# Window attention on one core: the query from fp32 products of unsplit columns, and two of three weighted values summed on GpSimd ahead of the transposes

### What is the reference?

```python
q = split(rmsnorm(x_tokens, gamma_q) @ Wq.T)
kn = rmsnorm(ctx, gamma_kv)
k = split(kn @ Wk.T)
v = split(kn @ Wv.T)
mask = (jnp.abs(ctx_pos - ctx_index_per_token[:, :, None]) <= 1)[:, None]
scores = jnp.einsum('bhqd,bhkd->bhqk', q, k) / math.sqrt(hd)
w = jnp.square(jax.nn.relu(scores))
w = jnp.where(mask, w, 0.0)
denom = jnp.maximum(w.sum(-1, keepdims=True), EPS_DEN)
out = jnp.einsum('bhqk,bhkd->bhqd', w / denom, v)
out = out.transpose(0, 2, 1, 3).reshape(B, T, D)
return x_tokens + out @ Wo.T
```

### What does the change do?

The query is no longer made from split operands. ScalarE scales the query weights by gamma into fp32 (in the space of `idx_bc`), and TensorE multiplies the columns as they were loaded: four fp32 products a pair in place of twelve fp32r ones. The high and low parts of the columns and of the query weights are not made. Columns have four slots, two of them in free space of `c_rows`, and a slot is loaded again once its query is done. On GpSimd a step now has the residual first, then the weighing, then a sum of the first and second weighted window; the transposes of pairs 0 to 13 take that sum and the third window, eight in place of twelve. The last two pairs keep twelve.

```diff
--- before.py
+++ after.py
@@ -183,6 +183,12 @@
         first_cT = cT[:, 0, :].rearrange("p (k r) -> p k r", k=KC)
         cT_sq = c_rows[:, :, :].rearrange("p u d -> p (u d)")[:, 0:B * KC * ROWS].rearrange(
             "p (u k r) -> p u k r", u=B, k=KC)
+
+
+        xT_more = c_rows[:, :, :].rearrange("p u d -> p (u d)")[:, B * KC * ROWS:B * KC * ROWS + 4 * KC * P].rearrange(
+            "p (u s k t) -> p u s k t", u=2, s=2, k=KC)
+        pair_cols = (xT[:, 0], xT[:, 1], xT_more[:, 0], xT_more[:, 1])
+        wq_scaled = idx_bc[:, :].bitcast(F32).rearrange("p (k n) -> p k n", k=KC)
 
         k_ps = pb("k_ps", [P, 2, 512])
         v_ps = pb("v_ps", [P, 2, 512])
@@ -261,8 +267,9 @@
         first_k_low = sem("first_k_low")
         first_v_ready = sem("first_v_ready")
         first_v_high = sem("first_v_high")
-        cols_high = sem("cols_high")
-        cols_split = sem("cols_split")
+        cols_loaded = (xT_loaded[0], xT_loaded[1], sem("cols_loaded2"), sem("cols_loaded3"))
+        wq_ready = sem("wq_ready")
+        weighed = sem("weighed")
         q_done = sem("q_done")
         pair_q = sem("pair_q")
         tile_k = sem("tile_k")
@@ -387,17 +394,19 @@
                     sp.dma_start(out[g // 2][:, 2 * (g % 2):2 * (g % 2) + 2, :],
                                  x_sb[:, 2 * g:2 * g + 2, :]).then_inc(stored, 16)
 
-                for g in range(2):
-                    sp.wait_ge(cols_split, g + 1)
-                    load_columns(g + 2)
+                def load_pair(g):
+                    sp.dma_start(pair_cols[g % 4], x_cols[g // 2, g % 2]).then_inc(cols_loaded[g % 4], 16)
+
+                for g in range(2, 4):
+                    load_pair(g)
                 for g in range(NP):
                     u = {0: 1, 1: None}[g] if g < 2 else made_in(g - 1)
                     if u is not None:
                         sp.wait_ge(hi_ready, u + 1)
                         place_table(u, u)
                     if g + 4 < NP:
-                        sp.wait_ge(cols_split, g + 3)
-                        load_columns(g + 4)
+                        sp.wait_ge(q_done, g + 1)
+                        load_pair(g + 4)
                     if g % 2 == 0 and g // 2 + 1 < B:
                         load_rows(g // 2 + 1)
                     if g >= 4:
@@ -488,16 +497,10 @@
             def near():
                 def square_context(first, end, loaded):
                     pool.wait_ge(loaded, 16)
+                    pool.wait_ge(cT_squared, 1)
                     nc.gpsimd.tensor_tensor(cT_sq[:, first:end, :, :].rearrange("p u k r -> p (u k r)"),
                                             cT[:, first:end, :].rearrange("p u n -> p (u n)"),
                                             cT[:, first:end, :].rearrange("p u n -> p (u n)"), ALU.mult).then_inc(cT_squared, 1)
-
-                def columns_low(g):
-                    pool.wait_ge(cols_high, g + 1)
-                    nc.gpsimd.tensor_tensor(xT_hl[:, g % 2, 1].rearrange("p s k t -> p (s k t)"),
-                                            xT[:, g % 2].rearrange("p s k t -> p (s k t)"),
-                                            xT_hl[:, g % 2, 0].rearrange("p s k t -> p (s k t)").bitcast(F32),
-                                            ALU.subtract).then_inc(cols_split, 1)
 
                 def weigh(g):
                     pool.wait_ge(tile_v_copied, 2 * g + 2)
@@ -507,7 +510,14 @@
                     nc.gpsimd.tensor_tensor(
                         wv[:, g % 2, :].rearrange("p (a d) -> p a d", d=HD),
                         v_sb[:, g % 2, :].rearrange("p (a d) -> p a d", d=HD),
-                        w_sb[:, g % 2, :].unsqueeze(2).to_broadcast([P, 2 * WIN * H, HD]), ALU.mult).then_inc(pair_wv, 1)
+                        w_sb[:, g % 2, :].unsqueeze(2).to_broadcast([P, 2 * WIN * H, HD]),
+                        ALU.mult).then_inc(weighed, 1)
+
+                def add_windows(g):
+                    pool.wait_ge(weighed, g + 1)
+                    tiles = wv[:, g % 2, :].rearrange("p (s j d) -> p s j d", s=2, j=WIN)
+                    nc.gpsimd.tensor_tensor(tiles[:, :, 0, :], tiles[:, :, 0, :], tiles[:, :, 1, :],
+                                            ALU.add).then_inc(pair_wv, 1)
 
                 def weigh_prior(s):
                     n = WIN * D
@@ -536,20 +546,18 @@
                     rows = x_sb[:, 2 * g:2 * g + 2, :].rearrange("p i d -> p (i d)")
                     nc.gpsimd.tensor_tensor(rows, o_sb[:, g % 2, :], rows, ALU.add).then_inc(pair_res, 1)
 
-                columns_low(0)
                 square_context(AHEAD, B, ctx_loaded)
-                columns_low(1)
                 split_wo()
                 for g in range(NP):
-                    if g + 2 < NP:
-                        columns_low(g + 2)
+                    if 3 <= g < NP - 1:
+                        residual(g - 3)
                     if g == NP - 1:
                         weigh_prior(0).then_inc(prior_wv, 1)
                         weigh_prior(1).then_inc(pair_wv, 1)
+                        residual(g - 3)
                     elif g >= 1:
                         weigh(g - 1)
-                    if g >= 3:
-                        residual(g - 3)
+                        add_windows(g - 1)
                 weigh_last()
                 residual(NP - 3)
 
@@ -653,12 +661,12 @@
                                          scale=first_rms[:, j:j + 1]).then_inc(
                         hi_ready if j == WIN - 1 else first_v_high, 1)
 
-                def columns_high(g):
-                    act.wait_ge(xT_loaded[g % 2], 16 * (g // 2 + 1))
-                    if g >= 2:
-                        act.wait_ge(q_done, g - 1)
-                    nc.scalar.activation(xT_hl[:, g % 2, 0].rearrange("p s k t -> p (s k t)"),
-                                         xT[:, g % 2].rearrange("p s k t -> p (s k t)"), ACT.Copy).then_inc(cols_high, 1)
+                def scale_wq():
+                    act.wait_ge(wq_here, 16)
+                    act.wait_ge(wkv_here, 32)
+                    for k in range(KC):
+                        nc.scalar.activation(wq_scaled[:, k, :], wq_raw[:, k, :], ACT.Copy,
+                                             scale=gq_sb[:, k:k + 1]).then_inc(wq_ready, 1)
 
                 def make_onehot(b):
                     bank = k_ps[:, 1, :] if b == 0 else kv_ps[:, :]
@@ -742,8 +750,7 @@
                 wkv_hi(0)
                 wkv_hi(1)
                 context_root_square(0, slice(0, AHEAD))
-                columns_high(0)
-                wq_hi()
+                scale_wq()
                 spread_rows()
                 spread_columns(0)
                 for j in range(WIN):
@@ -751,11 +758,9 @@
                 make_onehot(0)
                 query_copy(0)
 
-                columns_high(1)
                 first_values_high(0)
                 context_high(1)
                 first_values_high(1)
-                columns_high(2)
                 first_values_high(2)
                 square_tokens(0, 0)
                 square_tokens(0, 1)
@@ -765,7 +770,6 @@
                 rectify(0)
                 values_copy(0, 0)
 
-                columns_high(3)
                 make_onehot(1)
                 values_copy(0, 1)
                 ctx_sqrt(1, slice(AHEAD, B))
@@ -778,7 +782,6 @@
                 context_root_square(1, slice(AHEAD, B))
                 values_copy(1, 1)
 
-                columns_high(4)
                 values_copy(2, 0)
                 square_tokens(2, 0)
                 attention_high(0)
@@ -792,8 +795,6 @@
 
                 for g in range(3, NP):
                     copy_out(g - 3)
-                    if g + 2 < NP:
-                        columns_high(g + 2)
                     values_copy(g, 0)
                     square_tokens(g, 0)
                     attention_high(g - 2)
@@ -1106,10 +1107,8 @@
                 wkv_low(1)
                 for step in norms[1:]:
                     step()
-                wq_low(0)
                 dve.wait_ge(shifted, 1)
                 nc.vector.tensor_copy(first_rms[:, :], shifted_ps).then_inc(first_rms_ready, 1)
-                wq_low(1)
                 for j in range(WIN):
                     first_keys_low(j)
 
@@ -1374,13 +1373,15 @@
                     project(kv_ps[0:ROWS, :], cT_hl, wkv_hl).then_inc(kv_ready, 1)
 
                 def query(g):
-                    pe.wait_ge(cols_split, g + 1)
+                    pe.wait_ge(cols_loaded[g % 4], 16 * (g // 4 + 1))
                     if g >= 1:
                         pe.wait_ge(pair_q, g)
                     if g >= 2:
                         pe.wait_ge(pair_w, g - 1)
                     for s in range(2):
-                        last = project(q_ps[:, s * D:(s + 1) * D], xT_hl[:, g % 2, :, s], wq_hl)
+                        for k in range(KC):
+                            last = nc.tensor.matmul(q_ps[:, s * D:(s + 1) * D], pair_cols[g % 4][:, s, k, :],
```

(9 more changed lines are left out.)

### Where does the old version spend its time?

How to read it: one execution, slowest core, us unless ns; L and a number is a source line. 1 busy time by engine, 2 the same in 40 slices (tenths; PEclk the granted TensorE clock), 3 DMA queues, 4 the chain that set the end, 5 groups by cost and what they waited for, 6 DMA issues and landing times.

```text
span 130.5 us, 2801 instructions
## 1 busy us (share of the span) xinstructions
PE 118.9 (91%) x920; PEld 112.3 (86%) x920; DVE 102.6 (79%) x190; ACT 99.1 (76%) x242; POOL 86.9 (67%) x62
## 2 busy tenths in 40 slices
PE   0989998979899999999999999999999999997970
PEld 0879887957798998999899999999999999995870
DVE  3672599779959697989798979896989797899660
ACT  4476797687999888988898889887988898682500
POOL 5007075384729496789678968896889894949800
PEclk9999999999999999999999999999999999999997
DMA  3993213880666189782885288518794112020233
GB/s 59 298 365 110 78 20 116 204 311 2 245 160 162 46 209 294 198 222 74 267 209 181 48 293 205 181 48 306 195 264 167 41 39 80 5 80 0 80 148 111
DMA packets 11093, 19.98 MB, mean 153 GB/s; under 512 B 1712, under 2 KB 2992, under 8 KB 11072
## 3 DMA queue, kind: packets, MB, share of 16 engines
q1 hardware_dynamic: 10752, 19.31, 48.7%
q10 hardware_dynamic: 320, 0.43, 1.2%
HBM read 10.03 MB, written 4.19 MB: 109 GB/s over the span
## 4 chain that ended last, share of the span: by engine, by line
PE 75%; DVE 12%; DMA 4%; issue 3%; ACT 2%; SPq 1%; DVEq 0%; ACTq 0%
PE q_ps L1338 16%; PE o_ps L1338 16%; PE a_ps L1415 12%; PE k_ps L1388 8%; PE v_ps L1388 7%; PE kv_ps L1338 7%; DMA o_sb<-wkv 4%; DVE score L1054 3%; DVE prod L1046 2%; PE kv_ps L1367 1%; PE a_ps L1355 1%; PE k_ps L1415 1%; DVE table L991 1%; PE o_ps L1347 1%; ACT wkv_hl L607 1%
## 5 line engine op out<-in xcount | busy, mean ns | idle before, releaser
L507 POOL TENSOR_TENSOR wv<-v_sb,w_sb 128x1536 f32<-128x1536 f32 x14 | 39.5, 2820 | 3.9 <-DVE w_sb L1036 1.9
L497 POOL TENSOR_TENSOR xT_hl<-xT,xT_hl 128x512 fp32r<-128x512 f32 x16 | 20.6, 1286 | 30.0 <-ACT xT_hl L660 30.0
L1046 DVE TENSOR_TENSOR prod<-k_ps,q_sb 128x768 f32<-128x768 f32 x32 | 30.6, 957 | 8.5 <-PE k_ps L1388 5.4
L691 ACT ACTIVATE v_sb<-v_ps 128x768 f32<-128x768 f32 x31 | 25.2, 813 | 2.7 <-PE v_ps L1388 2.4
L1054 DVE TENSOR_REDUCE score<-prod 128x96 f32<-128x1536 f32 x15 | 26.2, 1744 | 0.0
L1338 PE MATMUL q_ps<-wq_hl,xT_hl 128*128 128x256 f32 x192 | 26.1, 284 | 0.1
L1338 PEld LDWEIGHTS q_ps<-wq_hl,xT_hl 128*128 128x128 f32 x192 | 24.5, 188 | 0.8 <-DVE wq_hl L960 0.4
L1338 PE MATMUL o_ps<-wo_hl,aT_hl 128*128 128x256 f32 x180 | 24.4, 284 | 0.5 <-DVE aT_hl L1066 0.5
L1338 PEld LDWEIGHTS o_ps<-wo_hl,aT_hl 128*128 128x128 f32 x180 | 22.9, 188 | 1.3 <-issue 0.7
L1415 PE MATMUL a_ps<-ident,wv 128*128 128x128 f32 x168 | 20.6, 273 | 0.0
L1415 PEld LDWEIGHTS a_ps<-ident,wv 128*128 128x128 f32 x168 | 18.7, 140 | 0.0
(11 more groups left out here) (123 smaller groups left out, 153.5 us busy)
## 6 DMA issues: line engine op xcount, KB each, us to landing
xT<-x_cols SPq DMA_DIRECT2D x16, 256.0 KB, 3.0
x_sb<-x_rows SPq DMA_DIRECT2D x8, 512.0 KB, 4.1
out<-x_sb SPq DMA_DIRECT2D x15, 256.0 KB, 3.2
table<-kv_hi SPq DMA_DIRECT2D x21, 128.0 KB, 2.4
table<-kv_lo SPq DMA_DIRECT2D x21, 128.0 KB, 2.4
o_sb<-wkv SPq DMA_DIRECT2D x1, 512.0 KB, 4.9
cT<-ctx_cols SPq DMA_DIRECT2D x1, 396.0 KB, 7.0
v_sb<-wq ACTq DMA_DIRECT2D x1, 256.0 KB, 3.5
```

The lines of the kernel that those rows point to most:

```text
L497: nc.gpsimd.tensor_tensor(xT_hl[:, g % 2, 1].rearrange("p s k t -> p (s k t)"), xT[:, g % 2].rearrange("p s k t -> p (s k t)"), xT_hl[:, g ...
L507: nc.gpsimd.tensor_tensor(wv[:, g % 2, :].rearrange("p (a d) -> p a d", d=HD), v_sb[:, g % 2, :].rearrange("p (a d) -> p a d", d=HD), w_sb ...
L691: nc.scalar.activation(v_sb[:, g % 2, s * n:(s + 1) * n], v_win[:, 0:n], ACT.Copy).then_inc(tile_v_copied, 1)
L1046: nc.vector.tensor_tensor(prod[:, s, :].rearrange("p (j d) -> p j d", j=WIN), k_win[:, 0:WIN * D].rearrange("p (j d) -> p j d", j=WIN), q_ ...
```

### How long did it take before?

| | |
|---|---|
| time, median of 3 | 132.73 us (132.44 to 132.88) |
| the profiled execution | 132.29 us, span 130.5 us |
| TensorE matmul busy | 118.9 us, 91% |
| TensorE weight load busy | 112.3 us, 86% |
| VectorE busy | 102.6 us, 79% |
| ScalarE busy | 99.1 us, 76% |
| GpSimd busy | 86.9 us, 67% |
| granted TensorE clock, mean | 0.993 |

### What did the forecast say?

The prediction took TensorE to bound the kernel where the change acts; its terms summed to +1.7 us, on 132.7 us 134.4, less 0.2 for the end, so 134.2 us, range 131.9 to 136.3.

### Faster or slower?

Run time went up by 2.6%.

The changed kernel took 136.07 us (135.92 to 138.15, four runs) against 132.81 (132.44 to 133.05, four runs): a ratio of 1.026, interval 1.0211 to 1.0308. It is slower. The forecast was 134.2 us, so the loss is 3.3 us where 1.5 were expected. Some executions of every kernel here, 138.15 us among them, are slow by over one per cent whatever the kernel, and the ratios leave them out.

A forecast was written before the change was run, and what follows sets the result against it.

The forecast's parts named there:

- TensorE's own sum: TensorE over 16 pairs: fp32 queries cost 4.7 to 7.2 us more, fewer transposes save 6.1, net -1.4 to +1.1 us.
- only the sum was taken as new on the path: GpSimd's added sum of two windows, about 1.29 us, was named as what is new on the path.
- stalls at the transposes behind GpSimd's sum: Steps without a context projection: the sum ends at 71.3, TensorE would be there at 70.7, so it stalls 0.6 us.
- three isolated steps without a projection: Three isolated short steps, each stalling TensorE behind GpSimd's sum: +1.8 us.
- four such steps in a row: Four short steps in a row: keys run ahead of the stall, so about every second step stalls, +0.9 us.
- the longer steps: Steps with a projection, over a microsecond longer: GpSimd's sum fits, giving -0.5 us.
- the start, with the first short step: Start of the kernel, freed of ScalarE's copies but with longer queries: about -0.5 us.
- the end: End of the kernel: the shorter transposes also pull it in, -0.2 us.
- The other side: Weighing and sum hide, the fp32 product costs 0.43 us, the start gains a microsecond: 131 us; faster was given 0.24.

### Why the forecast had the direction right and the size wrong

**The main cause.** The changed kernel loses its 3.3 us mostly because the query waits for the attention weights. The weights are made in the query's PSUM bank, so TensorE may start the query of pair g+1 only when those of pair g-1 are done. That closes a loop: query, output projection, keys, product, weights, next query. The query lies in it, and the transposes don't. From the start of one query to the start of the next, in a step without a projection, the loop took 5.69 us before, hidden under TensorE's 5.84 us of work in such a step; after the change it takes 6.03 us, and 7.43 with a projection. The longer query lengthened the loop, and the shorter transposes, which used to fill the time until the weights came, left a gap. With GpSimd's new sum left out and nothing else changed, two steps took 13.47 us, exactly as in the changed kernel (12.97 before), and the stretch from the first to the last pair's transposes took 85.56 us against 85.90 (82.71 before). So this wait by itself is enough for 2.9 of the 3.2 us lost there.

**A second loop nearly as long.** The weights also lead to the weighing (2.82 us), the sum (1.30) and the transposes. When only the query's wait was taken away, two steps still took 13.51 us, about 0.25 of it a side effect of that kernel, so about 13.25 by estimate. With both the wait and the sum gone (and the residual placed behind the weighing) they took 12.81 us, the stretch from the first to the last pair's transposes fell from 85.9 to 81.9 us, and the kernel took 133.12 us, 0.5% from the kernel before. The two waits stood side by side: each stood in time that the other would have cost, and so neither showed when it alone was removed. With one product of the query left out, which shortens both loops and TensorE's own work, the kernel took 132.12 us.

**TensorE's own sum is near zero.** Right. The fp32 product of 128 by 256 was estimated at 0.43 to 0.47 us from one of 128 columns. Where the query doesn't wait, four of them take 1.73 us, 0.43 each, against 1.44 for the twelve before. Eight transposes take 0.88 us against 1.31. Two steps of TensorE's own work are 12.81 us against 12.97. The Trainium skill (FP8 and Floating Point Precision, TensorE Precision Notes) gives true fp32 as four passes through the array. As an estimate from that, four times the 0.12 us of an fp32r product here would be 0.48; the trace has 0.43, and the trace decides. But where the query has to wait, the same eight instructions take 1.93 to 1.97 us: the start behind a wait costs 0.20 to 0.24 us that back-to-back products hide.

**The step that failed: only the sum was taken as new on the path.** The forecast put +2.7 us on stalls at the transposes behind GpSimd's sum, and took 0.5 us back in the longer steps, as if TensorE ran freely there. It left out the wait for the weights at the head of the query, which stood in the code. The stalls behind the sum are there (0.35 us of idle weight load in each alternate step, 0.6 was forecast), but they stand in time that the weights would have cost. The trace before the change held the warning. Two successive queries in it, and between them the attention weights that the second one waits for; those of the first were done at 67.04 us:

```profile
67.35 1.60 PE L1338 MATMUL q_ps<-wq_hl,xT_hl 128*128 128x256 f32 x12
...
72.63 0.25 DVE L1036 TENSOR_TENSOR w_sb<-w_raw,q_ps 128x96 f32<-128x96 f32 x1
...
73.04 1.66 PE L1338 MATMUL q_ps<-wq_hl,xT_hl 128*128 128x256 f32 x12
```

The first query starts 0.31 us after its weights, the second 0.16 us after (72.63 + 0.25 = 72.88). In the changed kernel, where the query does wait, it starts 0.14 us after them. So one of two queries could come about 0.17 us earlier and the other not at all, while the transposes shrank by 0.43 us in every step. By an estimate from these numbers a pair of steps loses 2 x 0.34 us of longer loop less 0.17 of room, about 0.5 us; measured, 13.47 less 12.97 is 0.50.

**The terms.** What the sum of the forecast was made of, and what the two traces show in place of each term, in us:

| term | forecast | measured |
|---|---|---|
| three isolated steps without a projection | +1.8 | +1.5 |
| four such steps in a row | +0.9 | +1.1 |
| the longer steps | -0.5 | +0.4 |
| the start, with the first short step | -0.5 | +0.9 |
| the end | -0.2 | -0.2 |
| sum | +1.5 | +3.7 |

The short steps come to 2.6 us where 2.7 were forecast. That is luck: with the sum left out a short and a longer step still took 13.47 us together (6.05 + 7.42 in place of 6.35 + 7.12), so the stall only moved time from one step to the next. The error shows where the forecast let TensorE gain. The first two longer steps rose from 7.29 and 7.11 us to 7.43 and 7.42 (7.43 both with the sum left out), and the others gave nothing back. The traces differ by 3.7 us and the medians by 3.3, because the traced execution of the kernel before took 132.29 us, less than each of the four timed ones.

**The start.** It was to gain 0.5 us, freed of ScalarE's copies. At first it did: in the changed kernel the third query started at 24.35 us against 25.48. Then TensorE's granted clock stood at 0.5 (1.2 GHz) from 25 to 28 us, that query took 3.28 us in place of the 1.89 of the queries ahead of it, and the first transposes came 0.7 us late. Both traces of the changed kernel have this, and that of the kernel with the weights in SBUF and the sum kept. The three kernels without the sum and the one with the shorter query don't; in the three the first transposes start at 31.1 to 32.2 us, against 31.75 before the change. What makes the clock fall there is open: TensorE's instructions ahead of it are the same in the changed kernel and in the three without the sum. In the traces it costs about 1.3 us, but it isn't the main part of the loss: in the stretch from the first to the last pair's transposes, which holds 3.2 of the 3.7 us, the clock is full in both kernels, and executions of the changed kernel with a mean clock of 0.995 and 0.996 had spans of 133.7 to 134.2 us against 134.0 to 134.3 with 0.985 and 0.986.

**The other side.** The strongest way to a faster kernel was that weighing and sum would hide, the product cost 0.43 us and the start gain a microsecond, for 131 us. Two of the three held nearly, the product's price and the start up to the clock's fall. It still wasn't faster, because the loop through the weights was not on the list.

### What carries over to other kernels?

Before counting what a shorter operation saves on the engine that is busy all the time, read how long after its other operand each neighbour starts: work that fills a gap saves only up to the gap, here under 0.2 us of 0.43. Follow every wait of the operation that grows, bank reuse included, and close the loop through it; where the loop is longer than the engine's sum of work, the loop sets the pace. And when taking one wait away changes nothing, take it away together with the next one before calling it harmless.

### What did the runs show of the hardware?

- A group of eight fp32 instructions (four products) that starts behind a semaphore takes 1.93 to 1.97 us, and 1.73 us when TensorE reaches it without waiting. Eight transposes: 1.10 and 0.88 us.
- A VectorE operation of 32 columns with two inputs took 0.19 us with one input in PSUM, in all 16 instances. With both in SBUF it took 0.19 to 1.07 us; the one at 98.40 took 0.83 us and ended 0.05 us after GpSimd's residual beside it. The Trainium skill (SBUF — State Buffer, Who interferes with whom) says that a VectorE instruction with two SBUF inputs contends with a GpSimd instruction that reads SBUF. The trace agrees: with the residual moved away, 15 of the 16 took 0.19 us.
- That the small steps of the weights were moved to SBUF and not to free columns of another PSUM bank has this reason: the Trainium skill (PSUM — Partial Sum Buffer, PSUM bank collisions raise a hardware error) says that two engines at different addresses of one bank and one quadrant of its partitions still collide. No run here shows it.
